# New queue orders for both runs of local attention, without warming products in them

**Profile.** The page is one execution under the profiler, slowest core; times in us unless marked ns, Lnnn a source line. Parts: engine busy times, 40 slices in busy tenths (PEclk is TensorE's granted clock), DMA queues, the critical chain, the costliest instruction groups (busy, mean ns, idle before and its releaser), DMA issues.

```text
span 473.4 us, 7907 instructions; the slowest of 8 cores (468.2 to 473.4 us)
## 1 busy us (share of the span) xinstructions
PE 380.3 (80%) x2802; PEld 290.9 (61%) x2802; DVE 328.0 (69%) x824; ACT 247.2 (52%) x728; POOL 188.8 (40%) x182
## 2 busy tenths in 40 slices
PE   4887888879799779686777777888878789686796
PEld 4666777746575556454666556676655567454685
DVE  2476767675666774858646589899987764858634
ACT  1242444342336665377563857765627665377551
POOL 1024333310442713718101265598863712718101
PEclk9998999999998999999999999899999989999989
DMA  8930000000000000000000000000000000000000
GB/s 228 345 138 0 2 1 1 2 1 0 1 0 2 1 1 1 0 2 1 2 1 0 0 3 0 2 0 1 1 0 1 3 1 0 2 1 0 2 12 11
DMA packets 1191, 9.15 MB, mean 19 GB/s; under 512 B 128, under 2 KB 384, under 8 KB 896
## 3 DMA queue, kind: packets, MB, share of 16 engines
q1 hardware_dynamic: 1152, 8.65, 5.8%
HBM read 8.39 MB, written 0.26 MB: 18 GB/s over the span
## 4 chain that ended last, share of the span: by engine, by line
PE 28%; DVE 19%; POOL 10%; ACT 7%; issue 6%; DVEq 0%; POOLq 0%; ACTq 0%
PE psum L1718 5%; POOL loc_inv_norm_sb L1967 5%; DVE loc_qk_sb L1829 3%; PE psum L1750 3%; PE psum L1214 2%; DVE loc_neg_top_sb L1839 2%; POOL loc_qk_sb L1955 2%; PE psum L1663 2%; ACT loc_prob_sb L1931 2%; PE psum L1781 2%; PE psum L1775 2%; PE psum L1682 2%; DVE loc_prob_sb L1848 2%; PE psum L1706 2%; PE psum L1740 2%
## 5 line engine op out<-in xcount | busy, mean ns | idle before, releaser
L1955 POOL TENSOR_TENSOR loc_qk_sb<-loc_qk_sb,loc_by_sin_sb 128x512 f32<-128x512 f32 x28 | 39.0, 1392 | 77.9 <-DVE loc_by_sin_sb L1808 77.9
L1931 ACT ACTIVATE loc_prob_sb<-psum,loc_neg_top_sb 128x128 f32<-128x128 f32 x128 | 45.3, 384 | 19.0 <-DVE loc_neg_top_sb L1839 18.7
L1452 POOL TENSOR_TENSOR ssm_read_sb<-wide_sb,ssm_c_row_sb 128x512 f32<-128x512 f32 x32 | 42.0, 1314 | 27.5 <-DVE wide_sb L1334 14.8
L1967 POOL TENSOR_TENSOR loc_inv_norm_sb<-loc_ss_sb,neg_half_sb 128x8 f32<-128x8 f32 x28 | 47.6, 1708 | 12.0 <-DVE loc_ss_sb L1820 11.5
L162 PE MATMUL psum<-pack_first_sb 128*128 128x128 f32 x310 | 43.6, 298 | 6.7 <-DMA pack_first_sb<-pack_first 6.7
L162 PEld LDWEIGHTS psum<-pack_first_sb 128*128 128x128 f32 x310 | 41.8, 214 | 8.7 <-DMA pack_first_sb<-pack_first 6.7
L1334 DVE TENSOR_TENSOR_SCAN wide_sb<-ssm_decay_sb,psum 128x512 f32<-128x512 f32 x28 | 33.9, 1213 | 4.7 <-PE psum L1178 4.4
L1663 PE MATMUL psum<-pack_loc_sb,loc_hT_sb 128*128 128x512 f32 x64 | 32.9, 624 | 3.5 <-ACT loc_hT_sb L1904 3.5
L1829 DVE SCALAR_TENSOR_TENSOR loc_qk_sb<-loc_inv_norm_sb,loc_qk_sb 128x512 f32<-128x512 f32 x32 | 28.3, 902 | 9.9 <-POOL loc_inv_norm_sb L1967 9.9
L1214 PE MATMUL psum<-ssm_read_sb,pack_first_sb 128*128 128x256 f32 x128 | 33.5, 389 | 2.1 <-POOL ssm_read_sb L1452 1.3
L1805 DVE TENSOR_TENSOR loc_qk_sb<-psum,rot_cos_sb 128x512 f32<-128x512 f32 x32 | 21.8, 682 | 13.6 <-PE psum L1663 13.6
(11 more groups left out here) (223 smaller groups left out, 939.3 us busy)
## 6 DMA issues: line engine op xcount, KB each, us to landing
pack_loc_sb<-pack_loc SPq DMA_DIRECT2D x1, 4232.0 KB, 28.1
pack_lin_sb<-pack_lin SPq DMA_DIRECT2D x1, 1926.0 KB, 14.0
pack_moe_sb<-pack_moe SPq DMA_DIRECT2D x1, 768.0 KB, 7.6
pack_ssm_sb<-pack_ssm SPq DMA_DIRECT2D x1, 679.0 KB, 29.3
pack_first_sb<-pack_first SPq DMA_DIRECT2D x1, 332.0 KB, 5.5
x_sb<-x SPq DMA_DIRECT2D x1, 256.0 KB, 3.6
out<-x_sb SPq DMA_DIRECT2D x2, 128.0 KB, 2.3
```

The costliest lines, as they stand in the source:

```text
L1452: nc.gpsimd.tensor_tensor(read[:, s], state[:, s], c_row[:, s:s + 1, :].broadcast_to([P, C, W]), ALU.mult).then_inc(read_ready, 1)
L1931: last = nc.scalar.activation(prob[:, a, cols], score_bank(a)[:, cols], ACT.Exp, bias=neg_top[:, a, g:g + 1], accum_out=total[:, a, g:g + 1])
L1955: nc.gpsimd.tensor_tensor(qk[:, j, half], qk[:, j, half], by_sin[:, j, half], ALU.add)\
L1967: nc.gpsimd.tensor_tensor(inv_norm[:, s, j, of(b)], ss[:, s, j, of(b)], k.neg_half[:, 0:HEADS], ALU.pow)\
```

**Old kernel.**

| what | us |
|---|---|
| time before, median of 3 | 474.69 (473.81 to 474.79) |
| the profiled execution's own time | 475.15 |
| its span on the slowest core (core 5) | 473.4 |
| spans of the eight cores | 468.2 to 473.4 |
| busy PE / DVE / ACT / POOL in the span | 380.3 / 328.0 / 247.2 / 188.8 |

**Computes.**

```python
# L0_attn_x: (16, 256, 128)
x = x + 0.5 * moe(ln(x)); x = x + linear_attention(ln(x)); x = x + 0.5 * moe(ln(x))
x = x + 0.5 * _L1_ffn_ref(_layernorm(x), ...)      # first run
x = x + _L1_attn_ref(_layernorm(x), ...)           # state space layer
x = x + 0.5 * _L1_ffn_ref(_layernorm(x), ...)      # second run

def _layer(x, wqkv, qs, ksc, wo, lg, lb, w1, b1, w2, b2):   # twice in each run
    h = shift_token(x)
    q, k, v = split(h @ wqkv)                      # 8 heads of 64
    q, k = l2norm(q) * qs, l2norm(k) * ksc
    q, k = rotary_xpos(q, k)
    o = local_attention(q, k, v)                   # window 64, each with the one before
    x = x + o @ wo
    h = layernorm(shift_token(x)) * lg + lb
    a, g = split(h @ w1 + b1)
    return x + (a * gelu(g)) @ w2 + b2
```

**Change tried.** The same steps are queued in another order on TensorE, VectorE, ScalarE and GpSimd, in all four layers. The four `keep_warm` calls in `run_pe` are gone (one has 5 products in each run's first layer; three have 1, 8 and 3 in each run's last). The load of the exponential's table moves from the end of the first layer of a run to behind the first copy of the second. The new WARM entry `tail_front` is read nowhere.

```diff
@@ -36,7 +36,7 @@
 
 WARM = {
     "moe_start": 10, "moe_gate": 4, "moe_scaled": 5, "lin_start": 15, "lin_layer": 9,
-    "loc_begin": {8: 4, 12: 13, 13: 2, 16: 15, 17: 1}, "loc_normed1": 5, "tail_normed": 8, "tail_up": 3,
+    "loc_begin": {8: 4, 12: 13, 13: 2, 16: 15, 17: 1}, "tail_front": 4, "tail_normed": 8, "tail_up": 3,
     "tail_out": 1, "ssm_start": 12, "ssm_out": 5, 
 }
 
@@ -2133,85 +2133,82 @@
     def run_pe(pe, r, follow):
         for l in range(LAYERS * r, LAYERS * (r + 1)):
             more = l + 1 < LAYERS * (r + 1)
-            scores(pe, l, 0, 0)
+            if l % LAYERS == 0:
+                scores(pe, l, 0, 0)
             transpose_rows(pe, l, 1)
+            if l % LAYERS > 0:
+                scores(pe, l, 0, 0)
             project(pe, l, 1, 0, KEYS)
             scores(pe, l, 0, 1)
             project(pe, l, 1, 0, QUERIES)
             project(pe, l, 1, 1, QUERIES)
             transpose_prob(pe, l, 0, 0)
+            project(pe, l, 1, 1, KEYS)
             transpose_prob(pe, l, 0, 1)
-            project(pe, l, 1, 1, KEYS)
+            project_v(pe, l, 1, 0)
+            project_v(pe, l, 1, 1)
+            weighted(pe, l, 0, 0)
             transpose_prob(pe, l, 0, 2)
-            project_v(pe, l, 1, 0)
-            weighted(pe, l, 0, 0)
-            project_v(pe, l, 1, 1)
             transpose_prob(pe, l, 0, 3)
+            weighted(pe, l, 0, 1)
             transpose_qk(pe, l, 1, 0, KEYS)
-            weighted(pe, l, 0, 1)
+            attention_out(pe, l, 0)
             transpose_qk(pe, l, 1, 1, KEYS)
             transpose_qk(pe, l, 1, 0, QUERIES)
-            attention_out(pe, l, 0)
             transpose_qk(pe, l, 1, 1, QUERIES)
             shift_rows(pe, l, 0)
             scores(pe, l, 1, 0)
             scores(pe, l, 1, 1)
             transpose_normed(pe, l, 0)
+            up(pe, l, 0, 0)
             transpose_prob(pe, l, 1, 0)
-            up(pe, l, 0, 0)
             up(pe, l, 0, 1)
+            transpose_prob(pe, l, 1, 1)
             up(pe, l, 0, 2)
-            transpose_prob(pe, l, 1, 1)
             transpose_prob(pe, l, 1, 2)
             transpose_prob(pe, l, 1, 3)
             down(pe, l, 0, 0)
             down(pe, l, 0, 1)
             down(pe, l, 0, 2)
             weighted(pe, l, 1, 0)
+            if more:
+                transpose_rows(pe, l + 1, 0)
+            weighted(pe, l, 1, 1)
+            if more:
+                project(pe, l + 1, 0, 0, KEYS)
             if not more and follow:
                 follow.pe(pe, 3)
-            if more:
-                transpose_rows(pe, l + 1, 0)
-            weighted(pe, l, 1, 1)
-            if more:
-                project(pe, l + 1, 0, 0, KEYS)
-            if not more and follow:
                 follow.pe(pe, 4)
+            if more:
+                project(pe, l + 1, 0, 0, QUERIES)
             attention_out(pe, l, 1)
             if more:
-                project(pe, l + 1, 0, 0, QUERIES)
-            if not more:
-                keep_warm(k, pe, psum[:, 3, :], WARM["tail_out"])
-            shift_rows(pe, l, 1)
+                project(pe, l + 1, 0, 1, KEYS)
             if not more and follow:
                 follow.pe(pe, 6)
-            if more:
+            shift_rows(pe, l, 1)
+            if more:
+                project_v(pe, l + 1, 0, 1)
                 project(pe, l + 1, 0, 1, QUERIES)
-                project(pe, l + 1, 0, 1, KEYS)
-            if not more:
-                keep_warm(k, pe, psum[:, 3, :], WARM["tail_normed"])
-            transpose_normed(pe, l, 1)
-            if more:
-                project_v(pe, l + 1, 0, 1)
-                keep_warm(k, pe, psum[:, 7, :], WARM["loc_normed1"])
             if not more and follow:
                 follow.pe(pe, 9)
             if more:
                 project_v(pe, l + 1, 0, 0)
-            if not more:
-                keep_warm(k, pe, psum[:, 3, :], WARM["tail_up"])
+            transpose_normed(pe, l, 1)
             up(pe, l, 1, 0)
+            if more:
+                transpose_qk(pe, l + 1, 0, 0, KEYS)
             up(pe, l, 1, 1)
-            if more:
-                transpose_qk(pe, l + 1, 0, 0, KEYS)
+            up(pe, l, 1, 2)
+            if more:
                 transpose_qk(pe, l + 1, 0, 1, KEYS)
-            up(pe, l, 1, 2)
             if not more and follow:
                 follow.pe(pe, 10)
+            if more:
+                transpose_qk(pe, l + 1, 0, 0, QUERIES)
             down(pe, l, 1, 0)
             down(pe, l, 1, 1)
             if more:
-                transpose_qk(pe, l + 1, 0, 0, QUERIES)
                 transpose_qk(pe, l + 1, 0, 1, QUERIES)
             down(pe, l, 1, 2)
 
@@ -2224,31 +2221,31 @@
             row_tops(dve, l, 0, 1)
             rotate(dve, l, 1, 0, KEYS)
             divide(dve, l, 0, 0)
+            head_squares(dve, l, 1, 0, KEYS)
             row_tops(dve, l, 0, 2)
+            row_tops(dve, l, 0, 3)
             divide(dve, l, 0, 1)
-            row_tops(dve, l, 0, 3)
-            head_squares(dve, l, 1, 0, KEYS)
+            rotate(dve, l, 1, 0, QUERIES)
+            head_squares(dve, l, 1, 0, QUERIES)
+            rotate(dve, l, 1, 1, KEYS)
             divide(dve, l, 0, 2)
-            rotate(dve, l, 1, 0, QUERIES)
+            divide(dve, l, 0, 3)
+            head_squares(dve, l, 1, 1, KEYS)
+            head_squares(dve, l, 1, 1, QUERIES)
             unit_norm(dve, l, 1, 0, KEYS)
-            rotate(dve, l, 1, 1, KEYS)
-            head_squares(dve, l, 1, 0, QUERIES)
-            head_squares(dve, l, 1, 1, QUERIES)
-            head_squares(dve, l, 1, 1, KEYS)
-            divide(dve, l, 0, 3)
             rotate(dve, l, 1, 1, QUERIES)
+            unit_norm(dve, l, 1, 1, KEYS)
             unit_norm(dve, l, 1, 0, QUERIES)
-            unit_norm(dve, l, 1, 1, KEYS)
             unit_norm(dve, l, 1, 1, QUERIES)
             add_attention(dve, l, 0)
             ffn_statistics(dve, l, 0)
             row_tops(dve, l, 1, 0)
+            row_tops(dve, l, 1, 1)
             ffn_normalize(dve, l, 0)
-            row_tops(dve, l, 1, 1)
             row_tops(dve, l, 1, 2)
+            ffn_affine(dve, l, 0)
             divide(dve, l, 1, 0)
             row_tops(dve, l, 1, 3)
-            ffn_affine(dve, l, 0)
             divide(dve, l, 1, 1)
             divide(dve, l, 1, 2)
             divide(dve, l, 1, 3)
@@ -2257,7 +2254,6 @@
             hidden(dve, l, 0, 2)
             if more:
                 add_ffn(dve, l, 0)
-                rotate(dve, l + 1, 0, 0, KEYS)
             if not more:
                 halve(dve, l, 0)
                 finish(dve, l, 0)
@@ -2265,30 +2261,36 @@
                 settle(dve, x_done, 1)
                 follow.dve(dve, 2)
                 follow.dve(dve, 3)
+            if more:
+                rotate(dve, l + 1, 0, 0, KEYS)
+            if not more and follow:
                 follow.dve(dve, 5)
+            if more:
+                head_squares(dve, l + 1, 0, 0, QUERIES)
+                head_squares(dve, l + 1, 0, 0, KEYS)
+            if not more and follow:
                 follow.dve(dve, 6)
                 follow.dve(dve, 7)
+            add_attention(dve, l, 1)
+            if not more and follow:
                 follow.dve(dve, 8)
-            add_attention(dve, l, 1)
-            if more:
-                head_squares(dve, l + 1, 0, 0, KEYS)
+            if more:
+                rotate(dve, l + 1, 0, 0, QUERIES)
             ffn_statistics(dve, l, 1)
             if more:
-                head_squares(dve, l + 1, 0, 0, QUERIES)
+                rotate(dve, l + 1, 0, 1, KEYS)
             ffn_normalize(dve, l, 1)
             if more:
+                head_squares(dve, l + 1, 0, 1, KEYS)
+            ffn_affine(dve, l, 1)
+            if more:
+                unit_norm(dve, l + 1, 0, 0, KEYS)
                 head_squares(dve, l + 1, 0, 1, QUERIES)
-                rotate(dve, l + 1, 0, 1, KEYS)
-                unit_norm(dve, l + 1, 0, 0, KEYS)
-                rotate(dve, l + 1, 0, 0, QUERIES)
-            ffn_affine(dve, l, 1)
-            if more:
-                head_squares(dve, l + 1, 0, 1, KEYS)
+                rotate(dve, l + 1, 0, 1, QUERIES)
+                unit_norm(dve, l + 1, 0, 1, KEYS)
             if not more and follow:
                 follow.dve(dve, 10)
             if more:
-                rotate(dve, l + 1, 0, 1, QUERIES)
-                unit_norm(dve, l + 1, 0, 1, KEYS)
                 unit_norm(dve, l + 1, 0, 0, QUERIES)
             hidden(dve, l, 1, 0)
             hidden(dve, l, 1, 1)
@@ -2309,72 +2311,72 @@
         for l in range(LAYERS * r, LAYERS * (r + 1)):
             more = l + 1 < LAYERS * (r + 1)
             copy_hT(act, l, 1)
+            if not more:
+                nc.scalar.preload_act_table_set(EXP_SET)
             exponential(act, l, 0, 0)
+            square_qk(act, l, 1, 0, KEYS)
             exponential(act, l, 0, 1)
-            square_qk(act, l, 1, 0, KEYS)
```

(137 more changed lines are left out.)

**After the run.** Run time went down by 2.5%.

The kernel takes 462.99 us (462.67 to 463.87, 4 runs) beside 474.74 us (473.81 to 478.14, 4 runs) for the kernel before. The ratio is 0.9748, 95% interval [0.9705, 0.9791]. The profiled execution took 463.87 us, with a span of 462.1 us on its slowest core (458.0 to 462.1 us over the cores). The forecast was 467.5 us, 461 to 475 us. On the chips of the experiments the kernel before took 490.81 and 489.67 us (medians of two sessions), as the cores of one or both dies mostly had a lower granted clock there (0.81 for 120 us and more in four of the traces), so an experiment is compared by its stages at a granted clock of 1.00 and by its fastest core.

What follows compares the result with a forecast made beforehand. It took each local attention layer as bound by a chain through four in-order queues, with no engine full. Its terms: 474.7 - 8 (four layers) - 1.2 (boundaries) + 2 (clock) = 467.5 us, range 461 to 475 us.

Steps and rivals of the forecast that it cites:

- GpSimd's chain of inverse norms and sin products sets the end of the first half: Before sequence 1's scores in each local attention layer: GpSimd ends about 2 us earlier; 2.0 of 2.5 us taken, 8 us in all.
- The late head squares are what holds GpSimd up: GpSimd idles 1.82 us before its first inverse norm because VectorE delivers head squares late; moving them behind the first divide helps.
- the strongest case that it gave for slower: An in-order queue blocks on a late input, costing 1 us a layer; about 480 us; slower by over 0.2%: 0.16.
- Output projection ahead of three transposes, 0.5 us a layer: On TensorE before the scores of sequence 1: moving attention_out ahead of three transposes frees about another 0.5 us.
- The layer boundary inside a run, 0.6 us each: At two boundaries, GpSimd's add_bias leaves the query path and projections start earlier: 2 x 0.6 = 1.2 us gained.
- Clock, 2 us lost: Without warming products TensorE idles and slows: 1.5 us charged for the end, 0.5 us for the first run's end.

**Why the forecast came near, and which steps failed.**

The change took 11.75 us off 474.74 us; the forecast was 7.2 us off 474.7, with a range that holds the 462.99 us. The main cause of the gain is the order of the queues in each layer's first half, from its first scores to the scores of sequence 1: these four halves fell from 98.74 to 89.72 us, 9.02 us of the 10.33 us that a typical core gained. With the warming products put back into the new orders, 5.62 us more were gained, all of it behind the first halves.

**GpSimd's chain of inverse norms and sin products sets the end of the first half: right, a little too large.** The forecast took GpSimd's end 2 us earlier and 0.5 us for the output projection, and of these 2.0 us a layer, 8 us in all. Measured from the first projection of sequence 1, GpSimd ended 1.25 us earlier (16.80 for 18.05 us), and with the output projection's 0.42 us first layers fell by 1.69 us. With the new orders of the four engines in that half alone every layer took 23.0 in place of 24.69 us. Second layers fell by 2.82 us: a further 1.14 us is the transposes of sequence 1's rows, moved ahead of the scores; together with the load of the exponential's table behind the first copy, and nothing else, they brought 24.69 to 23.55 us. The two sum to 2.83 us, the whole drop. The forecast hadn't named the second of these, and without it the four halves would have fallen by 6.76 us, so that its 8 us are near the 9.02 us partly by luck. (It also put a layer at 38 to 42 us, while the layers of a run begin some 60 us apart; no term hangs on that.)

**The late head squares are what holds GpSimd up: wrong.** With the head squares and their square moved early, and nothing else, the first half took 24.82 us, 0.13 us more than before. GpSimd's wait of 1.82 us ahead of its first inverse norm went away, and the wait ahead of its second sin product grew from 0.51 to 2.35 us, since the rotated block that it needs stood behind two divides on VectorE. That points to the rotations that now come ahead of divides as what helps; they were moved only together with other steps. Nor do three of the engines bring the gain by themselves: with the new orders of VectorE, ScalarE and GpSimd under TensorE's old order GpSimd did end as early (16.80 us), but the half took about 27.7 us, 3 us more than before. TensorE idled 2.41 us for a late divide with ready work behind it, and ran at the lower clock after that; where the clock stayed up, the half took 26.1 us. The forecast had costed the engines one by one; the strongest case that it gave for slower, an in-order queue that blocks on a late input, is what the change does without TensorE's part. Whether TensorE's order alone would bring a part was not tried.

**Output projection ahead of three transposes, 0.5 us a layer: right in size by the traces, not tried alone.** From GpSimd's end to the first score product behind the masks it took 3.59 us before and 3.17 us after, 0.42 us less.

**The layer boundary inside a run, 0.6 us each: too small.** From the scores of sequence 1 to the next layer's first scores 36.61 us became 35.41 us in the second run. With the warming products put back it took 35.01 us on the cores at a granted clock of 1.00 (median of all 35.31 us), which the 36.61 us had too, so the order brings 1.6 us and the removal takes 0.4 us back. The stage with the end of the first run and the state space layer, for which no gain was taken, fell by 1.19 us with the removal and by 3.03 us without it, and the end by 0.65 us without it. Which of the moves brings these 6.93 us behind the first halves (1.95, 3.03, 1.30 and 0.65 us) was not tried; that holds for the one that the forecast named too, the sum with the bias put behind the query path on GpSimd.

**Clock, 2 us lost: the mechanism was right and the size far off.** The forecast charged 1.5 us for the end and 0.5 us for the end of the first run. The wait that the products had filled at the end was 3.16 us, where it had said about 3 us. The end stage grew from 30.85 to 32.96 us although its order alone would have shortened it: with the products back it took 30.20 us, so leaving them out costs 2.76 us there. That is near the 2.5 us that the forecast gave as the most for six pairs of matmuls at the lower clock (the ups, which make the feed-forward's hidden values), of which it charged 1.5. In the last layer such a pair took 0.85 us at the lower clock, the 1.2 GHz level, and 0.43 us at the other, 2.4 GHz; TensorE had been busy 0.66 of 3 us before it fell. Over all stages putting the products back gained 5.6 us on the median core and 8.0 us on the fastest, and taking them out of the old orders lost 8.25 us on the fastest. The rest lies in the stage with the end of the first run and the state space layer, 1.84 us on the median core where the forecast had charged 0.5, and in the first run's layer boundary, 0.92 us where it had charged nothing. The Trainium skill, page "TensorE: Matmul & The Clock Gate", Part 1, says that the gate passes half or all of the pulses, by how busy the engine has lately been. The trace of the changed kernel agrees: 0.85 and 0.43 us for the same pair, and a granted clock of 0.50 in one stretch and 1.00 in others (a pair or a stretch in which it changes lies between).

On the median core the two parts are 329.69 to 313.74 us for the orders, 15.95 us less, and 5.62 us back for the removal, which leaves 10.33 us less. The forecast's 9.2 and 2 us were both low, and the two errors offset each other: that the time came out within 5 us is in part luck. The remaining 1.4 us of the 11.75 us is not in these stages of a typical core; the slowest core of the profiled execution began its first scores at 141.03 us before and at 138.96 us after, ahead of anything that was changed.

**What to carry to other kernels.**

Where four in-order queues feed each other, look for the item whose wait is last, and then move it together with what stands ahead of it in the queues that it feeds; one wait removed alone only reappears at the next input, and reordering some of the queues can cost more than the whole is worth: three without the fourth lost 3 us where all four gained 1.69 us. Products that keep TensorE busy in a wait are worth testing by themselves, since what they save can lie in stages behind the place where they stand. Cut the traces at fixed instructions and compare stages with the same granted clock: such a stage repeated here to 0.03 us while the median times of the same kernel differed by 16 us.

**What the runs showed of the hardware.**

The lower clock did not need a long unbroken wait ahead of it. With the new orders of VectorE, ScalarE and GpSimd alone TensorE was busy 1.56 us of 4 us, its longest wait was 2.41 us, and then it ran a 5 us stretch at a mean granted clock of 0.66. Nor does the program alone fix where such stretches fall: in one execution of the kernel before the same first half took 24.69 us at 1.00 on seven cores and 26.13 us at 0.93 on core 5. With the rows transposed first two stages saved 2.28 us, other stages had more of the lower clock, and the fastest core took 468.65 us against 467.3 us; whether the swap or the session moved those stretches is not shown. A third level stood in some experiments: with the four engines' new orders in the first halves alone, the half took 24.82 us at a granted clock of 0.81 on core 3, and 23.00 us at 1.00 on core 4.

On GpSimd an inverse norm, a power of 128x8 values, took 1.65 us, more than a sum over 128x512 (1.27 us), while a power of 128x2 values took 0.70 us. So here the number of powers counts for more than the size of the tile in what makes its chain long.
